# Products on constant columns, added to TensorE's queue in the heads of two expert layers

## The diff under test

`keep_clock` multiplies columns of the constant table by the identity into a bank that nobody reads at that time. In the first layer seven products of 512 columns on a zeroed tile come ahead of everything, and 15 products of 512 constant columns come between the last placement and the first transposes of expert rows. In the second layer products of 256 and 128 columns stand between the transposes and scores, and 38 products of 512 columns between the last placement and the first transposes of expert rows.

```diff
+            def keep_clock(times, columns, unread):
+
+                for _ in range(times):
+                    nc.tensor.matmul(unread[:, 0:columns], g.c("ident"), g.const[:, 0:columns], start=True, stop=True)
+
             if first:
+                pe.wait_ge(zeroed, 1)
+                for _ in range(7):
+                    nc.tensor.matmul(bank[6][:, :], xe[:, 0, 0, :], xe[:, 0, :, :].rearrange("p j d -> p (j d)"), start=True, stop=True)
                 pe.wait_ge(g.consts_loaded, 2 * 16)
                 pe.wait_ge(g.copied, 2)
             if attended:
                 for m in range(4):
                     project_last(m)
+                keep_clock(1, 256, bank[5])
             for q in range(4):
                 transposes(2 * q)
                 transposes(2 * q + 1)
+                if attended and q < 3:
+                    keep_clock(1, 256, bank[5])
                 score(2 * q)
+                if attended and q < 3:
+                    keep_clock(1, 128, bank[5])
                 score(2 * q + 1)
                 if not attended:
                     places_first(q)
             if attended:
                 places_all(0)
             places_all(1)
+            keep_clock(15 if first else 38, CAP, bank[6])
             transpose_in(0)
             transpose_in(1)
             up(0)
```

## The program it belongs to

```python
x = x + 0.5 * _L0_ffn_ref(_layernorm(x), router_w, w1, w2, bias)
x = x + _L0_attn_ref(_layernorm(x), Wq, Wk, Wv, Wgamma, Wf1, Wf2, Wog1, Wog2, norm_w, Wo)
x = x + 0.5 * _L0_ffn_ref(_layernorm(x), router_w, w1, w2, bias)

def _L0_ffn_ref(x, router_w, w1, w2, bias):          # 8 experts, top 2, capacity 512 rows
    scores = jax.nn.softmax(xf @ router_w, axis=-1)
    expert_weights, top_experts = jax.lax.top_k(scores, TOP_K)
    for k in range(TOP_K):
        y = _dispatch_compute(xf, top_experts[:, k], w1, w2, capacity)
        out = out + y * expert_weights[:, k][:, None]
...
def _dispatch_compute(xf, top_expert, w1, w2, capacity):
...
    h = jax.nn.gelu(jnp.einsum('ech,ehf->ecf', xe, w1), approximate=True)
    ye = jnp.einsum('ecf,efh->ech', h, w2)
```

## Baseline

| | |
|---|---|
| time, median of 3 | 807.34 us |
| the profiled execution: its time / its span | 806.15 us / 804.3 us |
| PE busy | 568.4 us (71%) |
| POOL (GpSimd) busy | 559.2 us (70%) |
| DVE (VectorE) busy | 461.1 us (57%) |
| ACT (ScalarE) busy | 310.9 us (39%) |

### Profiler output for the unedited kernel

How to read it: one execution, slowest core, us unless ns; L and a number is a source line. 1 busy time by engine, 2 the same in 40 slices (tenths; PEclk the granted TensorE clock), 3 DMA queues, 4 the chain that set the end, 5 groups by cost and what they waited for, 6 DMA issues and landing times. The chain is left out here.

```text
span 804.3 us, 9139 instructions
## 1 busy us (share of the span) xinstructions
PE 568.4 (71%) x2735; PEld 397.0 (49%) x2735; DVE 461.1 (57%) x1183; ACT 310.9 (39%) x610; POOL 559.2 (70%) x574
## 2 busy tenths in 40 slices
PE   4706999995366678787787877786780069999950
PEld 3603777774234345454444445564670047777740
DVE  6695212113663388888888888999869412121134
ACT  3512232262258474554636453431241022232620
POOL 1777776556179979899998989926306777775562
PEclk9999999998578789999999999999955579999985
DMA  9923444551403122404040413220201135456417
GB/s 309 402 89 116 149 149 148 182 156 35 112 0 72 46 65 54 105 13 118 1 117 8 111 39 80 60 59 0 80 26 42 52 111 167 133 165 190 136 36 212
DMA packets 79120, 83.35 MB, mean 104 GB/s; under 512 B 7540, under 2 KB 67619, under 8 KB 76000
## 3 DMA queue, kind: packets, MB, share of 16 engines
q1 hardware_dynamic: 70880, 66.49, 29.5%
q0 software_dynamic: 8192, 16.29, 5.9%
HBM read 53.90 MB, written 29.36 MB: 104 GB/s over the span
## 5 line engine op out<-in xcount | busy, mean ns | idle before, releaser
L1081 PE MATMUL att_ps_u<-att_Y_S,constants 128*128 128x256 f32 x256 | 91.8, 441 | 64.1 <-DVE att_Y_S L1633 63.1
L1081 PEld LDWEIGHTS att_ps_u<-att_Y_S,constants 128*128 128x128 f32 x256 | 40.0, 195 | 127.0 <-DVE att_Y_S L1633 124.7
L310 POOL DMA_INDIRECT dispatched_rows<-xnT,second_slot x64 | 62.3, 973 | 40.8 <-DVE second_slot L707 21.6
L319 POOL DMA_INDIRECT expert_outputs<-first_y,first_put_rows x64 | 63.7, 995 | 37.2 <-DVE first_y L807 20.0
L310 POOL DMA_INDIRECT dispatched_rows<-xnT,first_slot x64 | 62.4, 974 | 36.3 <-issue 18.9
L319 POOL DMA_INDIRECT expert_outputs<-second_y,second_put_rows x64 | 63.7, 995 | 32.7 <-issue 17.2
L1649 DVE TENSOR_TENSOR att_Y_S<-att_ps_u,att_K_bar 128x256 f32<-128x256 f32 x128 | 54.2, 423 | 43.4 <-PE att_ps_u L1081 41.1
L586 ACT ACTIVATE second_hT<-second_bank 128x512 f32<-128x512 f32 x64 | 38.2, 597 | 98.9 <-PE second_bank L448 98.9
L1081 PE MATMUL att_ps_o<-att_Z_S,constants 128*128 128x256 f32 x256 | 72.8, 383 | 0.0
L586 ACT ACTIVATE first_hT<-first_bank 128x512 f32<-128x512 f32 x64 | 38.2, 597 | 80.4 <-PE first_bank L448 80.4
L1651 DVE TENSOR_REDUCE att_ps_states<-att_Y_S 128x64 f32<-128x320 f32 x128 | 63.4, 495 | 4.4
(11 more groups left out here) (320 smaller groups left out, 1232.3 us busy)
## 6 DMA issues: line engine op xcount, KB each, us to landing
att_X_spread<-spread_columns SPq DMA_DIRECT2D x16, 1024.0 KB, 7.0
first_w<-in_L_ffn_w SPq DMA_DIRECT2D x32, 256.0 KB, 3.5
second_w<-in_L_ffn_w SPq DMA_DIRECT2D x32, 256.0 KB, 3.3
xnT<-expert_outputs SPq DMA_DIRECT2D x12, 512.0 KB, 6.7
dispatched_rows<-first_expert_rows SPq DMA_DIRECT2D x4, 1024.0 KB, 8.7
expert_outputs<-first_expert_rows SPq DMA_DIRECT2D x4, 1024.0 KB, 14.9
first_expert_rows<-dispatched_rows SPq DMA_DIRECT2D x16, 256.0 KB, 3.9
second_expert_rows<-dispatched_rows SPq DMA_DIRECT2D x16, 256.0 KB, 3.9
```

Source lines behind the costliest of these rows:

```text
L310: nc.gpsimd.indirect_dma_start(out=g.xe_dram, out_offset=bass.IndirectOffsetOnAxis(ap=R.slot[:, k, t:t + 1], axis=0), in_=xn[:, t, :], in_ ...
L319: nc.gpsimd.indirect_dma_start(out=g.y_dram, out_offset=bass.IndirectOffsetOnAxis(ap=put[:, n:n + 1], axis=0), in_=y[:, u, j, :], in_offse ...
L1081: return nc.tensor.matmul(out, w, x, start=start, stop=stop, skip_group_check=not (start and stop))
```

## Timing with the edit

New time over old: 0.998, so close to no change.

The changed kernel takes 805.26 us (median of 22 runs, 803.64 to 806.80) against 806.34 us for the kernel before in the same 22 rounds (804.76 to 810.67): a ratio of 0.998, 95% interval 0.9970 to 0.9989. That is 1.1 us, or 0.2%. The profiled execution of the changed kernel took 803.98 us, with a span of 802.2 us, so it is one of its quicker ones.

What follows compares the result with a forecast made beforehand. TensorE was taken to bound each expert layer once its first rows arrive, and before that the head's chain, then GpSimd's scatter descriptors. Gains of 3.5 and 2 us summed to 5.5, giving 801.8 us, range 797.0 to 806.5.

Steps and rivals of the forecast that it cites:

- 3.5 us in the second head: Second layer's head: likeliest gain, from a net 4 us if the small fillers hold the clock; GpSimd starts that much earlier.
- 2 us in the two first up-projections: After the gaps: 2 us counted of 4.4, 2 from the second layer and 2.4 from the first if the clock holds.
- the likeliest outcome: Whole kernel: faster, chance 0.69; within 0.3% had 0.23 and slower 0.08.
- The forecast's mechanism: No data moved; added products only shorten TensorE work now at half clock, and join TensorE's queue.
- the 4.4 us that a full clock would give: Second layer's eight transposes and first up-projection 2 us; first layer's up-projection, 6.05 against 3.60, 2.4 us.
- that even chance: First layer: the 15 products end near 62, seven idle microseconds early, so its 2.4 us clock gain counted half.
- 1.7 us of saved scores: Second head: the first 1.7 us saved on scores hides behind ScalarE's normalisation and gives no gain.
- the last (fourth) round's scores at full clock: Second head: two more rounds of about 1.97 + 3.5 us in the chain of waits; full clock saves some 5.3 us.
- an earlier start of GpSimd in the first layer: First layer: earlier scores start GpSimd about 1.9 us sooner, but the up-projection waits for VectorE's copy at 68.56.
- The danger named for the slow side: Second layer's gap: 38 fillers at 1.7 us each take 65 us and delay transposes about 24 us: 831 us; slower 0.08.

## Afterwards

### Why the prediction was wrong

The forecast was 801.8 us, 5.5 us under the 807.34 known then, from 3.5 us in the second head and 2 us in the two first up-projections. Measured were 805.26 us against 806.34 us for the kernel before. The time lay inside the range (797.0 to 806.5), but the likeliest outcome, a gain clear of 0.3%, did not come: it was 0.2%.

**The main cause: the added products (the fillers) leave TensorE idle just ahead of the work that they are to speed up, and the clock is down again when that work begins.** With 44 and 19 products in place of 38 and 15, and three more ahead of the first layer's up-projection, the first up-projections fell from 5.52 and 5.26 us to 3.67 each, and the kernel from 805.94 to 801.31 us. With the idle 1.37 us in the second head filled by three more small products the ratio to the kernel before was 0.9935 instead of 0.998, and with both 0.9879 (799.17 us against 808.17). The traces show these gains in the stretches meant, but not all of them: 6.7 of the last 9.0 us. In the second head the last scores, which have no filler at all, lose another 1.0 to 1.4 us to the half clock. The forecast's mechanism was right; what the change as written holds of it was priced too high in both terms.

**The two first up-projections (2 us forecast, nothing measured).** The forecast saw that the 38 products would leave "some 5 us idle, in which the clock may fall again", and that the 15 would end near 62 us, seven idle microseconds early; it then counted 2 of the 4.4 us that a full clock would give. The step that failed is that even chance. The idle time was 5.60 us, and 3.74 plus 3.15 us around two short transposes; the granted clock stood at 0.50 in both, and the products that it was to help took 5.26 us (4.53 before) and 5.52 us (6.05 before). The sum of the two is 10.78 against 10.58. Up to the end of these up-projections the first layer was 0.97 us quicker and the second, from its first placement, 0.88 us slower. With the 7, 15 and 38 products alone the kernel took 806.59 us, a ratio of 0.9994 (0.9976 to 1.0011).

The Trainium skill, page "TensorE: Matmul & The Clock Gate", section "HAM oscillation — how this bites in real kernels", describes the same loss for a kernel whose matmul groups wait for DMA: each wait puts the clock back, and each group starts at the low rate. Here the trace agrees: 76 pieces mostly at full clock, 5.60 us of waiting for a DMA, then the eight pieces of four products in 5.26 us instead of 3.60.

**The second head (3.5 us forecast, 2.7 in one trace, 1.0 in three).** The forecast had the right path: small fillers keep the full clock, the transposes and scores that run in 1.97 and 3.5 us halve, and GpSimd starts that much earlier. In the one trace where the clock held through the third round the head, from its first product to the first placement, was 23.46 us instead of 26.19. In three other traces with the same head it was 25.17, 25.17 and 25.18. Two steps failed.

- Of the wait for ScalarE's normalisation the forecast said only that 1.7 us of saved scores hide behind it. That saved time becomes 1.37 us in which TensorE stands still, and in those three traces the clock was down when the third round's eight transposes began (1.97 us instead of 1.09). From these transposes to the last round's scores it took 6.0 to 6.2 us instead of 4.7.
- The forecast counted the last (fourth) round's scores at full clock as well, but the change puts no filler among them. In all four traces the clock fell while they ran, and they took 2.93 to 3.38 us instead of 1.95.

Three more small products in the wait held the clock through the third round in both traces that had them, with heads of 22.47 and 23.46 us; the microsecond between the two is the last round's scores (1.95 and 2.93). So the forecast's 3.5 us is what the head gives when the clock holds to its end: 3.7 us, in one trace. No run put fillers among the last scores.

**Where the gain of the change as written comes from.** The second head, as far as the runs tell: with its small fillers alone the kernel took 805.89 us, the whole change beside it 805.94, the other products alone 806.59. The change's first trace, at 803.98 us, is one in which the third round held; its second, at 807.07 us, lost it, but also took 504.0 us instead of 501.9 between the two layers' heads. How much of the spread of 803.6 to 806.8 us is the head is therefore not shown.

**What was right.** The forecast said that an earlier start of GpSimd in the first layer would hardly help, since the up-projection waits for VectorE; that copy moved only from 68.56 to 68.12 us. But the start itself came 0.47 us earlier (19.16 against 19.63) and not 1.9: the seven opening products held the first transposes up to 11.26 us, from 9.95. The danger named for the slow side, fillers that stay at half clock and hold the transposes up by 24 us, did not come: the 38 products took 34.4 to 35.3 us in four traces and were done well before the rows.

### What to carry to other kernels

Work that only keeps TensorE's clock up must reach to the very start of the product that needs it: read the idle time in the bracket in front of that product in the new trace, and lengthen the filler until it is gone. A faster clock opens new idle places upstream (here a wait for ScalarE of 1.37 us), so look again at every wait inside the stretch after the first try. Read such a change from several traces, because the same instructions can meet either clock.

### What the hardware showed that was not expected

- The same instructions meet the clock's steps at different points from run to run. The seven opening products, which always start at 2.58 us, took 8.84, 8.36, 7.90, 8.22, 8.41 and 8.03 us in six traces. The Trainium skill, page "TensorE: Matmul & The Clock Gate", section "What's actually happening", says that the moment of the step varies between runs, by half a microsecond either way, because it depends on where in the activity monitor's window the first matmul lands. The six lengths vary too, but by more: at 0.43 us a piece at full clock (3.44 us for eight) and twice that at half, 0.94 us between the longest and the shortest is, by this estimate, a step that comes 1.9 us later. What it depends on no run here shows.
- An idle stretch as short as 1.37 us, amid small products, preceded a fall of the clock in three traces of four, while 2.05 us of idle time ahead of the second head, behind the denser end of attention, left the clock at 1.00 in all eight. The clock also fell with TensorE busy: in the kernel before, from 586 to 588 us, all 2.00 us were spent on scores of 8 columns, and the granted clock was 0.54, after 1.00 in the 2 us before.
- The rest of the first layer and attention, which no kernel here changes, took 501.3 to 504.0 us between the same two instructions in eight traces. In the two longest the granted clock from 290 to 400 us was 0.95, in the six others 0.98 or 0.99; that this is the whole reason is not shown. A single trace therefore says little about a difference of 1 to 2 us in the span; the cut by parts says more.
- For the first head of the kernel before, the profile's clock line stood at 1.00 from 0 to 60 us although eight transposes took 2.05 us there and 1.07 at full clock elsewhere; with products added at the start it showed 0.50 for 20 to 40 us, where eight transposes took 2.12 us. The trace of the kernel before holds no record of the clock ahead of about 74 us, and the line shows 1.00 there. Durations are the safer reading at the start of a trace.
